# Experts that read second-layer weights in place by register, and a reordered last chunk of attention

**Trace summary.** The page is one execution under the profiler, slowest core; times in us unless marked ns, Lnnn a source line. Parts: engine busy times, 40 slices in busy tenths (PEclk is TensorE's granted clock), DMA queues, the critical chain, the costliest instruction groups (busy, mean ns, idle before and its releaser), DMA issues.

```text
span 1804.4 us, 39731 instructions
## 1 busy us (share of the span) xinstructions
PE 1603.7 (89%) x15479; PEld 628.7 (35%) x15479; DVE 1532.8 (85%) x1816; ACT 1344.7 (75%) x2636; POOL 419.1 (23%) x805
## 2 busy tenths in 40 slices
PE   6794989365598999999999999999999999999998
PEld 5453853254495222222222222222222222222224
DVE  4762637758845999999999999999999999999983
ACT  3112647315442698999999999999999999999995
POOL 3372027426300002223132021420111202101020
PEclk9896989757797799999999999999999999999999
DMA  7214121303031001011011010110101101101111
GB/s 247 62 53 129 56 60 52 116 10 86 15 56 39 4 6 29 15 30 31 13 30 24 12 24 6 25 22 8 23 9 21 25 5 25 18 12 24 30 30 42
DMA packets 89579, 68.66 MB, mean 38 GB/s; under 512 B 32176, under 2 KB 78032, under 8 KB 89392
## 3 DMA queue, kind: packets, MB, share of 16 engines
q1 hardware_dynamic: 77872, 48.00, 10.7%
q0 software_dynamic: 11520, 18.12, 4.8%
HBM read 25.20 MB, written 23.18 MB: 27 GB/s over the span
## 4 chain that ended last, share of the span: by engine, by line
DVE 56%; PE 6%; issue 4%; DMA 2%; SPq 1%; POOL 0%; ACT 0%; POOLq 0%; DVEq 0%
DVE at_tops L1730 55%; PE bank L1602 2%; PE bank L1618 2%; DMA at_shiftT<-at_shift 1%; DMA queries<-at_shiftT 1%; DVE at_neg L1723 1%; PE bank L1590 0%; SPq L1441 0%; PE bank L1638 0%; PE bank L1636 0%; PE bank L1639 0%; SPq L1350 0%; DVE inverses L1336 0%; PE bank L1647 0%; SPq L1454 0%
## 5 line engine op out<-in xcount | busy, mean ns | idle before, releaser
L1730 DVE TENSOR_REDUCE at_tops<-bank 128x1 f32<-128x1024 f32 x1024 | 1171.4, 1215 | 15.9 <-PE bank L1590 15.1
L1692 ACT ACTIVATE experts_then_probs<-bank 128x512 f32<-128x512 f32 x2048 | 1104.9, 599 | 102.9 <-PE bank L1602 83.0
L1590 PE MATMUL bank<-keys,queries 64*128 64x512 bf16 x2048 | 631.5, 389 | 26.6 <-DVE at_tops L1730 21.2
L1618 PE MATMUL bank<-experts_then_probs,values 128*32 128x256 f32 x8192 | 642.2, 391 | 0.0
L1602 PE MATMUL bank<-queries,keys 64*128 64x512 bf16 x2048 | 623.9, 383 | 5.9 <-DMA queries<-at_shiftT 5.9
L1618 PEld LDWEIGHTS bank<-experts_then_probs,values 128*32 128x32 f32 x8192 | 167.9, 108 | 413.2 <-ACT experts_then_probs L1692 341.0
L1602 PEld LDWEIGHTS bank<-queries,keys 64*128 64x128 bf16 x2048 | 123.0, 93 | 424.3 <-ACT experts_then_probs L1692 385.6
L1509 POOL CAST at_shift<-at_neg 128x8 bf16<-128x8 f32 x64 | 12.2, 191 | 921.7 <-DVE at_neg L1723 921.7
L1590 PEld LDWEIGHTS bank<-keys,queries 64*128 64x128 bf16 x2048 | 116.4, 94 | 74.3 <-DVE at_tops L1730 68.6
L870 POOL DMA_DIRECT2D keys<-operand_parts x168 | 86.7, 524 | 1.4 <-issue 1.3
L289 POOL DMA_INDIRECT sorted_pairs<-g_rows,pair_slot x64 | 62.0, 969 | 45.2 <-DVE pair_slot L534 26.0
(11 more groups left out here) (257 smaller groups left out, 1385.0 us busy)
## 6 DMA issues: line engine op xcount, KB each, us to landing
queries<-operand_parts SPq DMA_DIRECT2D x192, 32.0 KB
keys<-operand_parts POOLq DMA_DIRECT2D x168, 32.0 KB
sorted_pairs<-zeros SPq DMA_DIRECT2D x16, 288.0 KB, 3.3
xnT<-at_sumsT SPq DMA_DIRECT2D x240, 8.0 KB
ep_slots<-sorted_pairs SPq DMA_DIRECT2D x4, 768.0 KB, 7.9
made_of_pairs<-ep_slots SPq DMA_DIRECT2D x4, 768.0 KB, 3.7
queries<-at_shiftT SPq DMA_DIRECT2D x192, 2.0 KB
sorted_tokens<-zeros SPq DMA_DIRECT2D x8, 312.0 KB, 3.4
```

Source lines behind the costliest of these rows:

```text
L1590: mm = nc.tensor.matmul(bank[:, unit_bank(u) + a % WIDE, :], queries[pair % 2][rows, at:at + P], keys[pair % 2][rows, kb * CHUNK:(kb + 1) ...
L1618: mm = nc.tensor.matmul(bank[32 * j:32 * j + 32, O_BANK, 0:HALF], values[pair % 2][:, kt, h, :], probs[:, s % PR, q * HALF:(q + 1) * HALF] ...
L1692: nc.scalar.activation(probs[:, s % PR, :], bank[:, bank_of(n, s), :], ACT.Exp).then_inc(p_ready, 1)
L1730: nc.vector.tensor_reduce(tops[:, m % 2, h * TPC + qt, kb // WIDE:kb // WIDE + 1], bank[:, at:at + WIDE, :].rearrange("p b n -> p (b n)"), ...
```

**Timings so far.**

- time, median of 3: 1802.87 us (1802.75 to 1803.92)
- profiled execution: its time: 1806.11 us
- profiled execution: its span: 1804.4 us, mean granted TensorE clock 0.939 of full speed
- busy: PE / DVE / ACT / POOL: 1603.7 / 1532.8 / 1344.7 / 419.1 us
- block 0's experts, TensorE's part: about 158 to 252 us of the span
- block 0's copies of weights (L652): 72, 496 ns each
- block 1's experts, TensorE's part: about 480 to 566 us
- block 1's copies (L1296 and L1297): 39 of each, 594 and 609 ns on average
- attention: about 568 us to the end
- last projection's bank taken (L1751): from 1800.23 us

**Task.**

```python
# block 0: each token goes to its 2 best of 8 experts (128 -> 256 -> 128)
h = relu(xs @ W1[e] + b1[e])
ye = h @ W2[e] + b2[e]
# block 1: each token goes to its best of 8 experts (128 -> 512 -> 128)
h = relu(x @ W1[e]);  y = h @ W2[e];  out = gate[e] * y
# block 1's attention: 16 heads of width 8, and the projection that ends it
scores = einsum('bqhd,bkhd->bhqk', q, k)
out = einsum('bhqk,bkhd->bqhd', softmax(scores), v)
return out @ wo.T
```

**Change tried.** In both blocks only the first layer's weights are copied into the ring. TensorE loads the tile's offset into a register of its own once for each tile, ahead of `turn` and `hidden(j + 1)`, and `made(j)` reads the second layer where it lies. Block 0's layout puts b1 and b2 ahead of W2, so that its copy shrinks from 642 to 386 columns; block 1 loses its second copy, its ring is released by `hidden` instead of `made`, and the next offset is loaded after a copy. The limits given with the register loads are gone. In attention's last chunk the tiles alternate between the two heads, and the last projections are split in two: the 112 rows first, the last pair's rows later.

```diff
@@ sorted_pairs_of_experts (block 0)
-        wt = sb("weights", [P, R, STRIDE0])
+        B1_AT, B2_AT, W2_AT = HIDDEN0, HIDDEN0 + HB, HIDDEN0 + HB + D
+        wt = sb("weights", [P, R, W2_AT])
...
-            def made(j):
+            def weights_of(j):
+                return pe.value_load(r0.weight_at[0:1, j:j + 1])
+
+            def made(j, at):
...
-                    mm = nc.tensor.matmul(bank[:, Y_BANK + u, 0:D], hT[:, u, i * P:(i + 1) * P], wt[:, u, W2_AT + i * D:W2_AT + (i + 1) * D],
+                    mm = nc.tensor.matmul(bank[:, Y_BANK + u, 0:D], hT[:, u, i * P:(i + 1) * P], WB[:, bass.ds(at + (W2_AT + i * D), D)],
...
             for j in range(SLOT_TILES0):
+                at = weights_of(j)
                 if j % TPC == 1 and j // TPC + 2 < NT:
                     turn(j // TPC + 2)
                 if j + 1 < SLOT_TILES0:
                     hidden(j + 1)
-                made(j)
+                made(j, at)
...
-                return dve.value_load(r0.weight_at[0:1, j:j + 1], min_val=0, max_val=(EXPERTS - 1) * STRIDE0)
+                return dve.value_load(r0.weight_at[0:1, j:j + 1])
...
-                nc.vector.tensor_copy(wt[:, j % R, :], WB[:, bass.ds(at, STRIDE0)]).then_inc(w_ready, 1)
+                nc.vector.tensor_copy(wt[:, j % R, :], WB[:, bass.ds(at, W2_AT)]).then_inc(w_ready, 1)
@@ sorted_experts (block 1)
-                pe.wait_ge(w2_ready, j + 1)
...
-                    mm = nc.tensor.matmul(bank[:, Y_BANK + u, 0:D], hT[:, u, i * P:(i + 1) * P], w2[:, u, i * D:(i + 1) * D],
+                    mm = nc.tensor.matmul(bank[:, Y_BANK + u, 0:D], hT[:, u, i * P:(i + 1) * P], W2[:, bass.ds(at + i * D, D)],
...
+            pe.wait_ge(k.experts_in, 32)
...
+                at = weights_of(j)
...
+            ahead = weights_of(0)
             for j in range(SLOT_TILES):
-                u = j % R
-                at = dve.value_load(r.weight_at[0:1, j:j + 1], min_val=0, max_val=(EXPERTS - 1) * r.hidden)
                 if j >= R:
-                    dve.wait_ge(y_ready, j - R + 1)
-                nc.vector.tensor_copy(w1[:, u, :], W1[:, bass.ds(at, r.hidden)]).then_inc(w1_ready, 1)
-                nc.vector.tensor_copy(w2[:, u, :], W2[:, bass.ds(at, HB * D)]).then_inc(w2_ready, 1)
+                    dve.wait_ge(h_ready, j - R + 1)
+                nc.vector.tensor_copy(w1[:, j % R, :], W1[:, bass.ds(ahead, r.hidden)]).then_inc(w1_ready, 1)
+                if j + 1 < SLOT_TILES:
+                    ahead = weights_of(j + 1)
@@ softmax_attention
-        keys_of = lambda s: s // G * 2 + s % 2
+        tile_of = lambda n, s: (s % 2, s // 2) if n == NCHUNKS - 1 else (head_of(s), s // G * 2 + s % 2)
...
-                pe.wait_ge(p_ready, n * S + G * g + 3 + half)
+                coupled = n == NCHUNKS - 1
+                pe.wait_ge(p_ready, n * S + G * g + (2 + 2 * half if coupled else 3 + half))
...
-                    s = G * g + 2 * h + half
+                    s = G * g + (2 * half + h if coupled else 2 * h + half)
...
+            def project_pairs(c):
+                pe.wait_ge(k.attn_scaled, QC + c + 1)
+                pe.wait_ge(gated, QC)
+                if c:
+                    pe.wait_ge(last_scaled, c)
+                for t in range(TPC):
+                    at = (QC + c) * CHUNK + t * P
+                    nc.tensor.matmul(bank[:, project_bank(QC + c), t * P:(t + 1) * P], attnT[0:ROWS, at:at + P], w.woT[0:ROWS, :],
+                                     start=(t == 0), stop=False, skip_group_check=True)
+
+            def project_last(c):
+                pe.wait_ge(last_scaled, c + 1)
+                for t in range(TPC):
+                    mm = nc.tensor.matmul(bank[:, project_bank(QC + c), t * P:(t + 1) * P], last_rows[:, c, t % 2 * P:(t % 2 + 1) * P],
+                                          w.wo_last[:, t // 2, :], start=False, stop=True, skip_group_check=True)
                 mm.then_inc(projected, 1)
...
-            ending.update({(NCHUNKS - 1, 16 + 5 * c): (project, QC + c) for c in range(QC - 1)})
+            ending.update({(NCHUNKS - 1, 15 + 4 * c): (project_pairs, c) for c in range(QC)})
+            ending.update({(NCHUNKS - 1, 17 + 4 * c): (project_last, c) for c in range(QC - 1)})
...
-            project(2 * QC - 1)
+            project_last(QC - 1)
```

More of the change, by code:

```diff
@@ L589, in sorted_pairs_of_experts @@
         group = lambda g: slots[:, FROM[g]:FROM[g + 1], :]
-        W2_AT, B1_AT, B2_AT = HIDDEN0, HIDDEN0 + HB * D, HIDDEN0 + HB * D + HB
         @block.sync
@@ L1204, in sorted_experts @@
         w1 = sb("w1", [P, R, r.hidden])
-        w2 = sb("w2", [P, R, HB * D])
         hT = sb("hT", [P, R, HB * P])
-        (rows_cleared, rows_ready, x_turned, xT_out, w1_ready, w2_ready, h_ready, h_out, y_ready, y_out) = (
-            sem(n) for n in ("rows_cleared", "rows_ready", "x_turned", "xT_out", "w1_ready", "w2_ready", "h_ready", "h_out", "y_ready",
+        (rows_cleared, rows_ready, x_turned, xT_out, w1_ready, h_ready, h_out, y_ready, y_out) = (
+            sem(n) for n in ("rows_cleared", "rows_ready", "x_turned", "xT_out", "w1_ready", "h_ready", "h_out", "y_ready",
                              "y_out"))
@@ L1253, in hidden, with weights_of, made @@
                 mm.then_inc(h_ready, 1)
-            def made(j):
+            def weights_of(j):
+                return pe.value_load(r.weight_at[0:1, j:j + 1])
+            def made(j, at):
                 u = j % R
                 pe.wait_ge(h_out, j + 1)
-                pe.wait_ge(w2_ready, j + 1)
                 if j >= R:
@@ L1290, in _, with weights_of @@
             dve.wait_ge(k.experts_in, 32)
+            def weights_of(j):
+                return dve.value_load(r.weight_at[0:1, j:j + 1])
+            ahead = weights_of(0)
             for j in range(SLOT_TILES):
-                u = j % R
-                at = dve.value_load(r.weight_at[0:1, j:j + 1], min_val=0, max_val=(EXPERTS - 1) * r.hidden)
                 if j >= R:
-                    dve.wait_ge(y_ready, j - R + 1)
-                nc.vector.tensor_copy(w1[:, u, :], W1[:, bass.ds(at, r.hidden)]).then_inc(w1_ready, 1)
-                nc.vector.tensor_copy(w2[:, u, :], W2[:, bass.ds(at, HB * D)]).then_inc(w2_ready, 1)
+                    dve.wait_ge(h_ready, j - R + 1)
+                nc.vector.tensor_copy(w1[:, j % R, :], W1[:, bass.ds(ahead, r.hidden)]).then_inc(w1_ready, 1)
+                if j + 1 < SLOT_TILES:
+                    ahead = weights_of(j + 1)
         @block.scalar
@@ L1599, in score @@
                 free_bank(n, s)
-                rows = head_rows(head_of(s))
-                at = keys_of(s) * P
+                h, kt = tile_of(n, s)
+                rows = head_rows(h)
+                at = kt * P
                 nc.tensor.matmul(bank[:, bank_of(n, s), :], keys[pair % 2][rows, at:at + P],
@@ L1624, in project @@
             def project(i):
-                c = i - QC
                 pe.wait_ge(k.attn_scaled, i + 1)
[L1627 to L1631, removed]
+                pe.wait_ge(m_out, NCHUNKS * UNITS)
                 for t in range(TPC):
                     at = i * CHUNK + t * P
[L1634 to L1640, removed]
+                    mm = nc.tensor.matmul(bank[:, project_bank(i), t * P:(t + 1) * P], attnT[:, at:at + P], w.woT[:, :], start=True, stop=True)
+                mm.then_inc(projected, 1)
+            def project_pairs(c):
[12 more added lines that the diff above has]
+                                          w.wo_last[:, t // 2, :], start=False, stop=True, skip_group_check=True)
                 mm.then_inc(projected, 1)
@@ L1852, in build @@
         blocks = hidden0 // P
-        w2_at, b1_at, b2_at = hidden0, hidden0 + blocks * D, hidden0 + blocks * D + blocks
+        b1_at, b2_at, w2_at = hidden0, hidden0 + blocks, hidden0 + blocks + D
         late_loads = [(of_expert[:, :, 0:hidden0], a["L0_ffn_W1"].rearrange("e d h -> d e h")),
                       (of_expert[:, :, b1_at:b2_at], a["L0_ffn_b1T"].rearrange("p (e b) -> p e b", b=blocks)),
-                      (of_expert[:, :, b2_at:], a["L0_ffn_b2"].partition_broadcast(P))]
+                      (of_expert[:, :, b2_at:w2_at], a["L0_ffn_b2"].partition_broadcast(P))]
         late_loads += [(of_expert[:, :, w2_at + i * D:w2_at + (i + 1) * D], a["L0_ffn_W2"][:, i * P:(i + 1) * P, :].rearrange("e p d -> p e d"))
```

**Predicted.** The prediction took VectorE to bound block 0's experts and TensorE the middle of block 1. Gains of 11 us (block 0), 2 (block 1's start) and 1 (ending) sum to 14 off 1802.87, so 1789 us, range 1779 to 1804.

**Effect.** The edit cost 2.3% of the run time.

The changed kernel took 1845.18 us (1844.02 to 1846.24) against 1802.81 us before: a ratio of 1.0234, 95% interval 1.0217 to 1.0252, so 42 us slower. The page of after: the span, busy times of the engines, and the two rows of the matmuls whose weights are now read in place (line, engine, operation, out<-in, count | busy us, mean ns | idle before).

What follows compares the result with a forecast made beforehand.

Steps and rivals of the forecast that it cites:

- the limit check was lost: Block 0's experts: dropping the limits on register loads also frees VectorE's queue of a check, for which nothing was counted.
- the register load hides: TensorE's queue, experts: one added load a tile, 0.30 us, is hidden by the queue running ahead, barely in block 0.
- the room that the prediction had read from short pieces of 0.07 us in attention: TensorE's queue: pieces issue in 0.07 us against 0.11 for experts' pieces, leaving 0.3 us a tile in block 0, twice in block 1.
- block 0 is bound by VectorE and gains 0.15 us a tile, 11 us: Block 0's experts: VectorE's copy falls from 642 to 386 columns, saving 0.15 us a tile, 11 us over 72 tiles.
- block 1 gains 2 us at its start: Start of block 1: copies took 2.10 us beside the memsets and half of them go, saving 2 us.
- the ending gains 1 us: Attention's last projection: half its pieces move ahead, about 1.7 us, but cost about 0.9 in the last chunk; net 1 us.
- The way to the other side: Both blocks' 111 tiles: the register load holds up TensorE, 0.3 us each, 33 us, giving 1812; slower by over 0.2%: chance 0.15.
- its largest term: Block 0's experts: 0.15 us a tile over 72 tiles, 11 us of the 14 us forecast.

**Why the prediction was wrong.**

The kernel got 42 us slower because a test of the offset runs on TensorE's queue ahead of every matmul that takes its address from a register. The two experts' stages hold 38.9 of the 40.6 us by which the stages grew. With limits given on TensorE's register loads alone, which puts one test at each load in place of one at each matmul, the changed kernel took 1802.58 us instead of 1845.18.

- **The step that failed: that the limit check was lost.** The prediction said that dropping the limits frees VectorE's queue of a check, and counted nothing for TensorE but a load of 0.30 us. The change does drop `min_val` and `max_val`, but the test comes back at each use: 144 matmuls in block 0 and 156 in block 1 each got a test of about 173 ns, an assertion of 18 ns and an address of 37 to 46 ns on TensorE's queue. Block 0 grew from 88.1 to 111.8 us, block 1 from 82.7 to 97.9. With the tests left out on TensorE alone the stages took 90.7 and 75.1 us, and the kernel 1799.07.
- **That the register load hides.** Right in block 1: its stage took 74.8 us with a load at each tile and 75.1 with one load in all, both without tests. Not quite right in block 0, where the load and the two addresses cost 4.8 us (85.6 against 80.8 us), 0.07 us a tile. The load (0.30) and the addresses (twice 0.046) put 0.39 us a tile on the queue, so about 0.3 of it hid, as much as the room that the prediction had read from short pieces of 0.07 us in attention. What it left out is the two addresses.
- **That block 0 is bound by VectorE and gains 0.15 us a tile, 11 us.** The copy shrank as estimated, from 0.50 to 0.36 us. But VectorE's own test moved too, from behind the copy to right ahead of it, and VectorE then sat idle 0.42 us before a copy. With TensorE's tests gone and VectorE's left, block 0 took 90.7 us, more than before; without either, 85.6. So even with every test gone the term was 2.5 us, not 11, where equal code differed by 1 us.
- **That block 1 gains 2 us at its start.** The mechanism was right and the size too small: in the runs without tests on TensorE the stage fell by 7 to 8 us, all of it in the first 25 us. TensorE hardly waited any more for copies, which took up to 2.2 us beside the memsets and 0.42 behind them, and its granted clock rose sooner: 0.92 instead of 0.58 in the second 5 us. How much each of the two gave was not tried apart.
- **That the ending gains 1 us.** About right: in the kernel before with the new ending alone, the ending took 28.7 us instead of 30.3, and the kernel 0.9990 of its time (0.9981 to 1.0000).
- **The way to the other side.** The prediction named TensorE's queue as the place, and put 1812 us on it, with a chance of 0.15 of being slower by over 0.2%. It charged the register load, which was not the cost; it did not ask what else a register address puts into the queue.

Without any test the kernel took 0.9923 of its time before, which on 1803 us is 1789, the number predicted. That is no support for the sum: its largest term was four times too large, and the start of block 1 made up for most of it. Left open: attention's own stage lasted between 1198.7 and 1205.5 us over the eight kernels, whose code there is the same up to the last chunk, and the 4.2 us that the changed kernel shows there were not traced further. Why block 0 hides less register work than block 1 was not tried apart either.

**What to carry to other kernels.**

Before an operand's address goes into a register, count the instructions that each use adds to that engine's own queue, and look where the limits of the value are tested: here a value with limits on its load was tested once, and one without them at every use. Dropping limits is no way to drop a test. A cost on the queue shows as idle time for `issue` and as groups that start too far apart, while the pieces themselves keep their length.

**What the runs showed of the hardware.**

A register load from on-chip memory takes 0.30 us on either engine's queue. Two register instructions take longer on VectorE's queue than on TensorE's: the test at a load 190 against 151 ns, an assertion 23 against 18, a ratio of about 0.8. The Trainium skill, "Advanced Engine Details and Errata", section Clock Domains, puts TensorE's sequencer at 1.2 GHz and VectorE's at 0.96, a ratio of 0.8; the traces agree in these two. The addresses show no such ratio, at 46 ns on VectorE and 37 to 46 on TensorE, but the sums in them differ.

TensorE's queue works ahead of its array far enough to hide about 0.65 us of register work a tile in block 1, where a tile has 16 pieces of 0.11 us: with the load (0.30), one test and its assertion (0.17) and four addresses (0.18) the stage took 75.2 us, and with one load in all 75.1. The changed kernel fits this: its load and four tests, assertions and addresses come to 1.25 us a tile, and its stage of 97.9 us is 0.58 us a tile longer, so 0.67 hid. With 8 pieces a tile in block 0, adding the one test at the load costs 6.2 us over 72 tiles (96.9 against 90.7 us), about half of its 0.17 us a tile, and VectorE in part holds up the shorter of the two.
